# A decoder on one core: in both self attentions, TensorE does the products with the values of one pair ahead of the transposes of the next pair

## What was changed

In the loop over the pairs, TensorE now does `weigh(i - 1)` before `transpose_probs(i)`. The first step (i = 0) is as before: transposes, then the product for the folded bias. The wait for `bias_ready` at i = 2 moves with `weigh`. Nothing is added to any other engine's list.

```diff
                 for i in range(PAIRS):
                     if i + 2 < PAIRS:
                         scores(i + 2)
+                    if i:
+                        if i == 2:
+                            pe.wait_ge(bias_ready[L], 1)
+                        weigh(i - 1)
                     transpose_probs(i)
                     if i == 0:
                         for sem_ready, count in values_all:
                             pe.wait_ge(sem_ready, count)
                         T.matmul(bank[1][:, 0:D], vbias.to_broadcast([P, P]), w, start=True, stop=True).then_inc(bias_psum[L], 1)
-                    else:
-                        if i == 2:
-                            pe.wait_ge(bias_ready[L], 1)
-                        weigh(i - 1)
                 project_half(0)
                 weigh(PAIRS - 1)
                 project_half(1)
```

## The computation

```python
x = x + self_attention_0(layernorm(x))    # layer norm inside too, 16 heads of 8, no mask
x = x + cross_attention_0(layernorm(x), ctx)   # 16 heads of 64, 1500 keys: most of the time
x = x + experts_0(layernorm(x))           # 8 experts, the best two weighed
x = x + self_attention_1(layernorm(x))    # rotary, 4 key heads for 16 query heads, causal
x = x + cross_attention_1(ctx, ctx, layernorm(x))
x = x + experts_1(layernorm(x))

# either self attention, per batch element and head
scores = q @ k.T / sqrt(8)
probs  = softmax(scores)                  # exp(scores - max) / sum
out    = (probs @ v) heads side by side, @ W_proj + b_proj
```

## Where the time went without the edit

| | |
|---|---|
| median of 3 runs | 1076.96 us (1076.36 to 1078.78) |
| profiled execution | 1079.63 us, its span 1077.7 us |
| PE busy over the span | 1009.7 us (94%) |
| DVE busy | 700.7 us (65%) |
| ACT busy | 599.0 us (56%) |
| POOL busy | 320.6 us (30%) |
| PE busy, 39 to 46 us (first attention) | 5.88 of 7.00 us |
| DVE busy, 39 to 46 us | 6.42 of 7.00 us |
| PE busy, 933 to 940 us (second attention) | 2.85 of 7.00 us |
| DVE busy, 933 to 940 us | 4.58 of 7.00 us |

### One profiled run, no edit

One profiled execution on the slowest core, in us unless ns is written; L12 is line 12 of the kernel. 1 busy time (PEld: TensorE's weight loads), 2 busy tenths in 40 slices (PEclk: granted clock), 3 DMA queues, 4 the chain that ended last, 5 costly groups with the idle time before them and its releaser, 6 DMA issues.

```text
span 1077.7 us, 19266 instructions
## 1 busy us (share of the span) xinstructions
PE 1009.7 (94%) x6720; PEld 824.0 (76%) x6720; DVE 700.7 (65%) x1638; ACT 599.0 (56%) x1342; POOL 320.6 (30%) x284
## 2 busy tenths in 40 slices
PE   6788899999999999999999999998999998679987
PEld 4454788988988988888888898895577784457757
DVE  4843878878878878887888887871221126654387
ACT  3533766766766676676676676670133333425464
POOL 8203043233323313313314324310311125510041
PEclk9999999999999999999999999999999998899999
DMA  5000001011011010010100100000235570059100
GB/s 140 2 30 30 28 30 58 29 34 52 29 43 42 29 53 32 33 53 29 56 29 29 57 29 29 29 1 1 74 84 161 161 212 1 2 172 259 29 1 19
DMA packets 25581, 59.47 MB, mean 55 GB/s; under 512 B 2980, under 2 KB 16292, under 8 KB 25540
## 3 DMA queue, kind: packets, MB, share of 16 engines
q1 hardware_dynamic: 25540, 58.91, 17.7%
HBM read 58.44 MB, written 0.46 MB: 55 GB/s over the span
## 4 chain that ended last, share of the span: by engine, by line
PE 76%; DVE 13%; issue 4%; ACT 3%; POOL 2%; DMA 1%; SPq 1%; DVEq 0%; POOLq 0%; ACTq 0%
PE psum L1359 12%; PE psum L1351 7%; PE psum L1367 6%; PE psum L1369 6%; PE psum L1368 6%; PE psum L1353 6%; PE psum L1352 6%; PE psum L1498 5%; PE psum L1486 5%; DVE work L968 3%; PE psum L1442 2%; PE psum L1458 2%; PE psum L1540 2%; PE psum L1560 2%; DVE pTB_lo L984 2%
## 5 line engine op out<-in xcount | busy, mean ns | idle before, releaser
L968 DVE TENSOR_REDUCE work<-psum 128x1 f32<-128x500 f32 x336 | 224.8, 676 | 103.9 <-PE psum L1353 103.9
L686 ACT ACTIVATE work<-psum,work 128x500 f32<-128x500 f32 x336 | 223.3, 680 | 46.4 <-DVE work L970 46.4
L1359 PEld LDWEIGHTS psum<-ident_sb,work 128*125 128x125 f32 x1344 | 193.8, 187 | 22.8
L1359 PE MATMUL psum<-ident_sb,work 128*125 128x128 f32 x1344 | 196.6, 273 | 0.0
L1351 PE MATMUL psum<-cT_hi,q_hi 128*128 128x500 f32 x336 | 152.6, 454 | 11.1 <-ACT work L686 8.7
L693 ACT ACTIVATE pTB_hi<-psum 125x512 fp32r<-125x512 f32 x192 | 111.4, 599 | 79.2 <-PE psum L1359 76.8
L1353 PE MATMUL psum<-cT_hi,q_lo 128*128 128x500 f32 x336 | 130.8, 389 | 0.0
L1352 PE MATMUL psum<-cT_lo,q_hi 128*128 128x500 f32 x336 | 130.5, 389 | 0.0
L693 ACT ACTIVATE pTA_hi<-psum 125x512 fp32r<-125x512 f32 x144 | 86.3, 599 | 72.2 <-PE psum L1359 70.0
L984 DVE TENSOR_TENSOR pTB_lo<-psum,pTB_hi 125x512 fp32r<-125x512 f32 x192 | 119.8, 680 | 4.9 <-ACT pTB_hi L693 4.9
L502 POOL CAST cn_hi<-craw 125x768 fp32r<-125x768 f32 x32 | 26.4, 826 | 221.3 <-PE psum L1369 119.9
(11 more groups left out here) (239 smaller groups left out, 1786.6 us busy)
## 6 DMA issues: line engine op xcount, KB each, us to landing
craw<-ctx_in SPq DMA_DIRECT2D x16, 750.0 KB
ctraw<-ctxT_in SPq DMA_DIRECT2D x16, 750.0 KB, 4.2
ect<-ctxT_in SPq DMA_DIRECT2D x16, 750.0 KB, 6.9
ecr<-ctx_in SPq DMA_DIRECT2D x16, 672.0 KB
w1s<-w_in SPq DMA_DIRECT2D x8, 256.0 KB, 3.5
w2s<-w_in SPq DMA_DIRECT2D x8, 256.0 KB, 2.9
ecr<-ctx_in SPq DMA_DIRECT2D x16, 78.0 KB
fw_sb<-fw_in SPq DMA_DIRECT2D x2, 512.0 KB, 5.1
```

The source lines that it names most:

```text
L686: A.activation(prow[t % 2][:, c * CW:(c + 1) * CW], bank[c][:, 0:CW], ACT.Exp, bias=nmax[:, t % 2:t % 2 + 1], accum_out=csum[:, t, c:c + 1 ...
L968: V.reduce_max(cmax[:, t % 2, c:c + 1], bank[c][:, 0:CW], AX.X).then_inc(chunk_max, 1)
L1359: ins = T.transpose(bank[3 + c][0:KW, j * P:(j + 1) * P], prow[t % 2][:, (CB * c + j) * KW:(CB * c + j + 1) * KW], ident[:])
```

## Forecast, written ahead of the run

The prediction took VectorE, nearly full, to bound the first attention and a latency chain the second. Terms: 1.4 + 1.5 - 1.0 + 0.8 = 2.7 us saved, giving 1074.3 us, range 1072.5 to 1076.6.

## On the chip

The kernel now needs 0.50% less time.

| | median | range |
|---|---|---|
| kernel before, beside the change | 1077.83 us | 1076.36 to 1080.23 (6 runs) |
| changed kernel | 1071.15 us | 1069.98 to 1073.13 (6 runs) |
| ratio | 0.9950 | 0.9937 to 0.9964 (95%) |

The change takes 0.50% away (0.36 to 0.63%), or 3.9 to 6.8 us of 1077.83. A ratio here is an estimate from all executions with its interval, and not the quotient of the two medians, which would be 0.9938. Forecast were 1074.3 us with a range of 1072.5 to 1076.6: the way was right, the size too small. In a second comparison, with both kernels on one chip, it was 1072.13 against 1076.10 us, ratio 0.9951 (0.9934 to 0.9967).

The account below looks back on a forecast made before the run.

Parts of the forecast that it names:

- The place of the gain: In both attention loops: no work is removed, only waits; in the first, VectorE's for weigh, every second pair, about 0.45 us.
- First loop: First attention: VectorE gets back at most its wait for weigh, about 0.5 us in each of three steps, 1.4 us.
- Second loop: Second attention, a latency chain: weigh ends about 0.5 us earlier, on the chain for pairs 0, 2 and 4, 1.5 us.
- Delayed transposes covered by ScalarE's exponential: First attention: transposes come about 1.5 us later, but ScalarE's next exponential precedes their copies and covers nearly all of it.
- Given back in the two tails: End of each loop: last transposes wait behind weigh, first half's projection starts about 0.5 us later; minus 2 x 0.5 us.
- The clock: Both tails, clock at 0.66: less idle time before may win a microsecond more in either if it holds; counted 0.8 us.
- Nothing behind the attentions hides the gain: After the attentions: the context's transfer waits for the last normalise and moves along, so the gain is not hidden.

## Looking back

### Why the time fell by more than was forecast

**The main cause.** `weigh` needs both copies of its pair. TensorE's list had the next pair's transposes ahead of it, and they start only when the first of these copies has freed their bank: they began 0.72 us after the start of the copies (40.80 against 40.08 us) and held the engine for 1.0 us, while the second copy ended at 41.15. So `weigh` began at 41.79, 0.64 us after its input was complete. With `weigh` first it begins 0.05 us after the copies (41.22 against 41.17), VectorE gets the sums 0.6 us earlier, and that is on the path of both loops. In the kernel before the first of `weigh`'s products stands here:

```profile
41.79 0.65 PE L1266 MATMUL psum<-pTa,va 112*32 112x64 f32 x32
```

With the order changed in the first attention alone the kernel took 0.23% less (0.09 to 0.36), in the second alone 0.30% less (0.16 to 0.44), in both 0.50% less (0.36 to 0.63). With the last step of both loops put back to the old order it still took 0.52% less (0.32 to 0.73), so the gain comes from the steps before it.

**What the order gives by itself, at full clock**, from traces in which the clock granted to TensorE did not fall to half speed in the stretch: the first attention goes from 29.25 to 27.71 us (from VectorE's second maximum, that of pair 1, to the first update of X), 1.54 us. For the second I add up undisturbed pieces. In the old order the reciprocal of pair 0 comes 11.03 us after the first mask addition, three times two pairs take 8.93 us, and the update follows 1.20 us after pair 6's reciprocal: 39.02 us. In the new order it is 10.44 + 8.34 + 8.33 + 8.34 + 1.95 = 37.40 us. The 8.93 us is measured from pair 0 to 2 and from 2 to 4 in traces of the kernel before. From 4 to 6 it is the same 8.93 us where only the last step was in the old order, and in the run with filler products in the last wait. That is 1.62 us, and 3.2 us for both loops.

**Step by step.** The forecast was a sum: 1.4 us in the first loop, 1.5 in the second, 1.0 given back in the tails (the stretch behind the last loop step, up to the update of X), 0.8 for the clock, in all 2.7 us.

- The place of the gain, said to be waits of VectorE for `weigh`: right. In the first attention it waited for the sums three times between the second maximum and pair 5 (0.56, 0.45 and 0.45 us), and in the changed kernel not once.
- First loop, forecast 1.4 us: 1.70 us (sixth reciprocal at 24.21 us behind the second maximum before, 22.51 after; the four traces with the old order here agree within 0.01 us, and so do the four with the new one). The forecast took the idle time in the brackets, which is 1.46 us for the three waits. A wait also costs the 0.08 us by which back-to-back instructions of VectorE overlap (reciprocal at 42.44, the instruction ahead of it ending at 42.52): 0.45 + 0.08 = 0.53, where 7.17 - 6.63 = 0.54 was measured, and 1.46 + 3 x 0.08 = 1.70.
- Second loop, forecast three times 0.5 = 1.5 us: the order gives 0.59 us for pairs 0, 2, 4 and also 6. `weigh` starts 0.05 us after the copies, not 0.15, and I had left pair 6 out, which is set against the tail below.
- Delayed transposes covered by ScalarE's exponential: right. In the first trace of the changed kernel the copies follow the exponential without a gap in both loops, but for the last pair, which has no exponential ahead of its copies. In the second trace one pair's copies waited 0.74 us for them, where the granted clock was 0.69.
- Given back in the two tails, forecast 1.0 us: 0.15 us in the first (5.20 against 5.05 us) and 0.16 us in the second (1.95 - 1.20 = 0.75 us later, less pair 6's 0.59). The forecast had the projection of the first half, which the update of X waits for, 0.5 us later. In the first attention, behind the start of pair 6's copies, TensorE's first product comes 0.4 us later (1.12 us against 0.72) but the projection ends only 0.23 us later (4.12 against 3.89). Of that VectorE's own work hides 0.07: in the old order X did not wait for the projection at all, in the new one it waits 0.67 us. This is the term that was most wrong in size: 1.0 us against 0.31.
- So without the clock the forecast sum was 1.4 + 1.5 - 1.0 = 1.9 us, and the runs show 1.70 + 1.78 - 0.31 = 3.2 us, with 1.78 for pairs 0, 2 and 4. The order alone would still have come out within the forecast range; what carried the time below it is the part that stays open.
- The clock, forecast 0.8 us as a prize for less idle time ahead of the tails. This is the step that failed in kind. The fall to half speed at 52 to 56 us was read as a property of the first tail. It was one of this execution: the same order ran that tail at full clock in two other traces (5.04 us instead of 6.52). In the second tail the old order did lose 1.40 to 1.51 us to half speed in all three traces without filler, but where only the last step was in the old order it lost nothing there, and the new order lost 0, 1.45 and 1.51 us in its three. In the two traces of the changed kernel, falls in the second attention cost nothing in one and 0.84 + 1.45 = 2.3 us in the other.
- Nothing behind the attentions hides the gain: right. From the update of X to the end it was 132.8 and 132.89 us before, 132.9 and 132.91 after.

**What stays open.** The comparisons measured 5.4 us and 5.3 us by their ratios (at the least 3.9 and 3.6 us; by the medians 6.7 and 4.0 us), the order gives 3.2. The rest, 0.4 us at the least, the order by itself doesn't explain. The traces point to falls of the clock on the path: beyond the undisturbed lengths the two attentions lost 5.1 and 2.9 us in the two traces of the kernel before, and 0 and 2.3 us in the two of the changed kernel. Where only one attention had the new order, the second attention lost 1.95 us in the old order and 2.3 us in the new. Whether the new order makes such falls rarer or cheaper, or the draws were kind, so few traces can't tell; no run forced the clock either way. The mean granted clock of whole executions doesn't settle it: on the chip of the second comparison it was 0.9887 over six of the changed kernel and 0.9873 over 28 of the kernel before, with single executions scattering by 0.002. Part of the rest may also lie where no order changed, between the two attentions, which took 842.74 to 845.62 us from trace to trace. The attempt, 12 filler products in the last wait of the old order, took 2.94 us instead of 1.4 and lengthened the first tail by 0.92 us. In the second attention they left TensorE idle for 1.41 us instead of 4.36, and the products behind ran at full clock; that is one trace, and a hint only.

The Trainium skill, "TensorE: Matmul & The Clock Gate", section "Part 1: The HAM clock gate", says that the hardware judges TensorE's activity in windows that run freely and do not start with the kernel, and that the moment at which the clock rises therefore shifts from run to run. The traces show the like for a fall: with the same order, and the same 2.99 of 6 us of TensorE work ahead of it, the clock fell at 52 to 56 us in one execution and not there in two others.

### What to carry to other kernels

Where an engine does two independent jobs in a fixed list, put the one whose input is ready first and whose result is waited for ahead of the one that waits for a later input; then see in the trace whether the delayed job hides behind another engine's order, as here behind ScalarE's exponential. Count a removed wait for every turn of the loop that has it, the last too, and with the overlap that back-to-back instructions regain. Before a half-speed stretch is priced as the work of an order, look for it in a second trace of the same kernel, and compare windows that hold the same instructions.

### What the runs showed of the hardware

- Ahead of the first attention's tail, where the granted clock fell to half, TensorE was never idle for as long as 2 us in a piece: it was busy 2.99 of the 6 us before, with waits of 1.23 and 1.78 us. In the second trace of the same kernel the same work, shifted by 0.45 us, made it busy 2.99 of 6 us too, with waits of 1.24 and 1.77 us, and the clock did not fall. So what TensorE did in this stretch does not by itself decide.

```profile
46.45:52.45 6.00, 2.99 (x98) 2.31 (x87) 4.85 (x7) 3.68 (x6) 0.00 (x0) 1.00 0.01 3
```

- A fall costs between nothing and 1.5 us, according to where it lands. In the changed kernel's first trace one at 916 to 920 us left the reciprocal of pair 4 where it is without a fall (27.11 us behind the first mask, with 18.78 at pair 2: 8.33 us); one at 934 to 938 us in the second trace lengthened the last stretch from 1.95 to 3.40 us.
- A product of two fp32 tiles of 128x128 took 0.245 us (12 in 2.94 us).
